# Causal attention from 32-row tiles of fp32r keys and queries held on chip, with the tile of queries outermost

## The diff under test

Scores come from fp32r keys and queries that stay in SBUF. The keys are held as a high part and a rest, and so are the queries, in two copies (by head of a pair, the other head's rows zero). A group's 128 rows are four row tiles of 32 (two heads each); a step of scores covers one tile of queries, 8 heads and two to three blocks of keys. For each block and row tile there are three passes (high by high, high by rest, rest by high), and then one or two bf16 matmuls that subtract the maximum and, on the edge of the diagonal, add the mask; each row tile writes its own PSUM bank. The copy to DRAM and back, the cut in three bf16 parts and the mask on POOL are gone. The maxima run as two row tiles of 64 into two banks. Tile 0 of the queries is now finished for both groups before tile 1, so the output product and the first norm and transform of tile 0 lie among the last steps of attention. The butterflies of the down weights move from DVE to POOL, other copies move between ACT and DVE, and the order lists of all engines are new. The layers behind keep their form. Cut to its core:

```diff
+BLOCKS_OF = (((0, 1), (2, 3, 4), (5, 6, 7)), ((0, 1), (2, 3), (4, 5), (6, 7), (8, 9), (10, 11, 12), (13, 14, 15)))
+STEPS = [(g, t, bs) for t in range(OT) for g in range(G) for bs in BLOCKS_OF[t]]
+OPENS = {(g, t): min(n for n, s in enumerate(STEPS) if s[:2] == (g, t)) for g in range(G) for t in range(OT)}
+CLOSES = {(g, t): max(n for n, s in enumerate(STEPS) if s[:2] == (g, t)) for g in range(G) for t in range(OT)}
+PROB_SLOTS = 3
...
-                def send(u):
-                    n, (kind, c, g) = SPLIT_NO[u], u
-                    sp.wait_ge(sem("parts_done"), n + 1)
-                    dst = scr_q[g] if kind == "q" else scr_k[g, :, :, :, CH * c:CH * c + CH]
-                    sp.dma_start(dst.rearrange("a d h n -> (d h) a n"), parts[:, n % P_SLOTS, :, 0:width(u)]).then_inc(sem(f"stored{n % P_SLOTS}"), 16)
-
-                def stack(u):
-                    n, (kind, c, g) = SPLIT_NO[u], u
-                    sp.wait_ge(sem(f"stored{n % P_SLOTS}"), 16 * (n // P_SLOTS + 1))
-                    heads = slice(GH * g, GH * g + GH)
-                    for block0, part0, count in Q_RUNS if kind == "q" else K_RUNS:
-                        rows = slice(DH * block0, DH * (block0 + count))
-                        if kind == "q":
-                            sp.dma_start(qs[rows, heads, :], scr_q[g, part0:part0 + count].rearrange("a d h n -> (a d) h n")).then_inc(sem(f"q_stacked{g}"), 16)
-                        else:
-                            cols = slice(CH * c, CH * c + CH)
-                            sp.dma_start(ks[rows, heads, cols], scr_k[g, part0:part0 + count, :, :, cols].rearrange("a d h n -> (a d) h n"))\
-                                .then_inc(sem(f"k_stacked{g}{c}"), 16)
...
+                def low_keys(c, g):
+                    wait_for(pool, ("split_k", c, g))
+                    cols = slice(CH * c, CH * c + CH)
+                    nc.gpsimd.tensor_tensor(klo[:, g, cols], whole((c, g)), khi[:, g, cols].bitcast(fp32), ALU.subtract).then_inc(sem("k_low"), 1)
...
-                for n in range(len(SCORES)):
-                    heads, _, nq = qcols(n)
-                    pool.wait_ge(sem("exp_done"), n + 1)
-                    blk = probs[:, SLOT_ORDER[n % PROB_SLOTS], 0:heads * nq].rearrange("p (h q) -> p h q", h=heads)[:, :, 0:QB]
-                    nc.gpsimd.affine_select(out=blk, in_=blk, compare_op=ALU.is_ge, fill=0.0, base=LAST_PLACE,
-                                            pattern=[[0, heads], [CORES, QB]], channel_multiplier=-1).then_inc(sem("masked"), 1)
...
+                def maxima(g, i, k0):
+
+                    o = ("M", g, i, k0)
+                    nk = dict(pieces_of(i))[k0]
+                    free(o)
+                    wait_for(pe, ("spread", g, i // (MBLOCKS // 2)))
+                    pe.wait_ge(sem("k_high"), RANK[("split_k", k0 // CH, g)])
...
+                    for r in range(HALVES):
+                        rows = slice(P // 2 * r, P // 2 * r + P // 2)
+                        last = nc.tensor.matmul(bank(o, r)[:, 0:nk], qspread[rows, g, i, :], khi[rows, g, k0:k0 + nk], start=True, stop=not masked)
+                    if masked:
+                        for r in range(HALVES):
+                            rows = slice(P // 2 * r, P // 2 * r + MQ)
+                            last = nc.tensor.matmul(bank(o, r)[:, nk - SEEN:nk], chosen[rows, :], causal[r][rows, :], start=False, stop=True)
+                    last.then_inc(sem("M"), 1)
...
                 def scores(n):
-                    g, b, head0, _ = SCORES[n]
-                    heads, in_bank, nq = qcols(n)
-                    free_scores(("S", n))
-                    if n % PER_G == 0:
-                        pe.wait_ge(sem(f"q_stacked{g}"), STACK_IN)
-                        name, value = read_of(("T", g, NCH - 1))
-                        pe.wait_ge(sem(name), value)
-                        pe.wait_ge(sem("k_ones"), 32)
-                    if b % TPC == 0 and head0 == GH * g:
-                        pe.wait_ge(sem(f"k_stacked{g}{b // TPC}"), STACK_IN)
-                    for h in range(heads):
-                        at = nq * (h % in_bank)
-                        last = nc.tensor.matmul(bankU[:, score_bank(("S", n)) + h // in_bank, at:at + nq], ks[0:KM, head0 + h, P * b:P * b + P],
-                                                qs[0:KM, head0 + h, QB * b:OWN], start=True, stop=True)
-                    last.then_inc(sem("score_done"), 1)
...
+                    o = ("S", n)
+                    g, t, bs = STEPS[n]
+                    free(o)
+                    wait_for(pe, ("rows", g, t))
+                    wait_for(pe, ("q_low", g))
+                    wait_for(pe, max((("k_low", b // TPC, g) for b in bs), key=lambda u: RANK[u]))
+                    if n == 0:
+                        pe.wait_ge(sem("rows_set"), 2 * R)
+                    for b, at, nq in columns_of(n)[0]:
+                        q0, keys_of = first_query(t, b), slice(P * b, P * b + P)
+                        masked = QB * b >= P * t
+                        for step, (a, c) in enumerate(PASSES):
+                            for r in range(R):
+                                rows = slice(P // R * r, P // R * r + P // R)
+                                nc.tensor.matmul(bank(o, r)[:, at:at + RH * nq], (khi, klo)[a][rows, g, keys_of], qsp[c][rows, g, :, q0:P * t + P],
+                                                 start=(step == 0), stop=False, skip_group_check=True)
+
+                        for left, first, end in ((edge, 0, QB), (None, QB, nq)) if masked else ((None, 0, nq),):
+                            if first == end:
+                                continue
+                            for r in range(R):
+                                rows, h = slice(P // R * r, P // R * r + P // R), RH * (r % (R // HALVES))
+                                dst = bank(o, r)[:, at:at + RH * nq].rearrange("p (h q) -> p h q", h=RH)[:, :, first:end]
+                                last = nc.tensor.matmul(dst, (left[r] if left else ones)[rows, :], mrow[rows, g, h:h + RH, q0 + first:q0 + end],
+                                                        start=False, stop=True, skip_group_check=True)
+                    last.then_inc(sem("S"), 1)
...
-                    nc.scalar.copy(part(u, 0), unit_bank(u)).then_inc(sem("part1_done"), 1)
...
+                def split_queries(g):
+                    src = bank(("q", g))[:, 0:OWN]
+                    wait_for(act, ("q", g))
+                    act.wait_ge(sem("small_in"), 16)
+                    nc.scalar.copy(q32[:, g, :], src).then_inc(sem("q_copied"), 1)
+                    for h in range(RH):
+                        last = nc.scalar.activation(qsp[0][:, g, h, :], src, ACT.Identity, scale=vec("parity", h, 1))
+                    last.then_inc(sem("split_q"), 1)
+
+                def split_keys(c, g):
+                    src = bank(("k", c, g))
+                    wait_for(act, ("k", c, g))
+                    nc.scalar.copy(khi[:, g, CH * c:CH * c + CH], src).then_inc(sem("k_high"), 1)
+                    if split_before((c, g)):
+                        wait_for(act, ("k_low",) + split_before((c, g)))
+                    nc.scalar.copy(whole((c, g)), src).then_inc(sem("split_k"), 1)
+
...
+                def exponential(n, p):
+                    wait_for(act, ("S", n))
+                    if n >= PROB_SLOTS:
+                        wait_for(act, ("V", n - PROB_SLOTS))
+                    width = columns_of(n)[1]
+                    nc.scalar.activation(probs[:, n % PROB_SLOTS, 2 * p:2 * p + 2, 0:width], score_pair(n, p)[:, :, 0:width], ACT.Exp,
+                                         scale=DH ** -0.5).then_inc(sem("exp"), 1)
```

The new orders in one place, PE around the end of tile 0 and the end of attention (`M` a maxima piece, `S` and `V` a step's scores and values, second entry the PSUM banks):

```diff
+    (("S", 11), ("U2", "U3", "U0", "U1")), (("had", 0, 0), ()), (("M", 1, 6, 512), ("M0", "M1")), (("V", 10), ("T0",)),
+    (("S", 12), ("U2", "U3", "U0", "U1")), (("T", 1, 1), ("M0",)), (("V", 11), ("T0",)), (("S", 13), ("U2", "U3", "U0", "U1")), (("V", 12), ("T0",)),
...
+    (("S", 19), ("U2", "U3", "U0", "U1")), (("V", 18), ("T0",)), (("V", 19), ("T0",)), (("up", 0, 0, 0), ("U0",)), (("R", 1, 1), ("T1",)),
```

More of the change, by code:

```diff
@@ L36 @@
 LAST_PLACE = CORES - 1
[L39 to L47, removed]
+R = 4
+RH = GH // R
+HALVES = 2
+HH = GH // HALVES
+MQ = P // HH
+MBLOCKS = OWN // MQ
+SEEN = MQ * CORES
 VW = DH + 1
-STACK_IN = 16 * len(Q_RUNS)
 PASSES = ((0, 0), (0, 1), (1, 0))
@@ L56 @@
 TILES_BEFORE = [0] + [OT + TPC * c for c in range(NCH + 1)]
[L58 to L82, removed]
@@ L85 @@
[L85 to L102, removed]
@@ L146 @@
[L146 to L168, removed]
@@ new lines, with reader @@
+BANKS = dict(PE)
+SEQUENCE = {"PE": [o for o, _ in PE], "DVE": DVE, "ACT": ACTS, "POOL": POOL}
+RANK = {}
+for _ops in SEQUENCE.values():
+    _count = {}
+    for _o in _ops:
+        if _o[0] != "warm":
+            RANK[_o] = _count[_o[0]] = _count.get(_o[0], 0) + 1
```

(135 more changed lines are left out.)

1011 lines of the change are left out of this document (427 added, 584 removed), and 35 rows, old and new, of the table PE.

## The computation

```python
x = x + _L0_attn_a_ref(_layernorm(x, axis=-1), ...)   # 16 heads of 16, causal, 2048 x 2048
x = x + _L0_ffn_ref(_layernorm(x, axis=-1), ...)      # 256 -> 1024 -> 256 with Hadamard transforms
x = x + _L0_attn_b_ref(_layernorm(x, axis=-1), ...)
x = x + _L0_ffn_ref(_layernorm(x, axis=-1), ...)
```

```python
scores = jnp.einsum('bhqd,bhkd->bhqk', q, k) * scale
scores = jnp.where(causal, scores, -jnp.inf)
probs = jax.nn.softmax(scores, axis=-1)
attn = jnp.einsum('bhqk,bhkd->bhqd', probs, v)
return attn.transpose(0, 2, 1, 3).reshape(b, s, D_MODEL) @ w_o
```

## Baseline

| what | value |
|---|---|
| time, median of 3 runs (all runs) | 204.11 us (201.37 to 205.38) |
| profiled execution, its span on the slowest core | 202.8 us |
| spans of the eight cores | 190.5 to 202.8 us |
| PE busy | 175.5 us (87%), 1747 matmuls |
| DVE busy | 134.9 us (67%), 295 instructions |
| ACT busy | 93.7 us (46%), 157 instructions |
| POOL busy | 78.7 us (39%), 118 instructions |
| share of PE in the chain that ended last | 65% |
| moved by DMA | 19.17 MB in 17,060 packets |

### Its profile

The page is one execution under the profiler, slowest core; times in us unless marked ns, Lnnn a source line. Parts: engine busy times, 40 slices in busy tenths (PEclk is TensorE's granted clock), DMA queues, the critical chain, the costliest instruction groups (busy, mean ns, idle before and its releaser), DMA issues.

```text
span 202.8 us, 4429 instructions; the slowest of 8 cores (190.5 to 202.8 us)
## 1 busy us (share of the span) xinstructions
PE 175.5 (87%) x1747; PEld 130.4 (64%) x1747; DVE 134.9 (67%) x295; ACT 93.7 (46%) x157; POOL 78.7 (39%) x118
## 2 busy tenths in 40 slices
PE   4955696989999779089999999949999999889994
PEld 3733584868888556065556755626678898767884
DVE  5273899579887887234878966999356436838242
ACT  2344586374657533054455666845562332123320
POOL 5424567765655831011111575999340101111000
PEclk9996699699999969757999999995599999999999
DMA  4996001558779699999940100000000000000001
GB/s 115 262 288 124 16 3 39 130 143 167 167 160 283 109 244 216 222 178 324 309 145 3 55 3 0 3 0 3 5 3 0 0 3 0 0 0 0 3 2 52
DMA packets 17060, 19.17 MB, mean 95 GB/s; under 512 B 976, under 2 KB 16336, under 8 KB 16784
## 3 DMA queue, kind: packets, MB, share of 16 engines
q1 hardware_dynamic: 16080, 17.83, 36.5%
q10 hardware_dynamic: 960, 1.06, 1.6%
HBM read 14.96 MB, written 3.80 MB: 92 GB/s over the span
## 4 chain that ended last, share of the span: by engine, by line
PE 65%; DVE 13%; DMA 8%; POOL 6%; issue 4%; ACT 2%; SPq 1%; DVEq 0%
PE bankU L762 11%; PE bankT L650 9%; PE bankU L627 9%; DMA xin<-x 8%; PE bankM L587 8%; PE bankM L790 6%; PE bankU L552 5%; PE bankU L565 5%; POOL probs L508 3%; DVE mx L992 3%; DVE xin L980 3%; POOL ug L514 2%; PE bankM L678 2%; PE bankT L780 2%; DVE xT L987 2%
## 5 line engine op out<-in xcount | busy, mean ns | idle before, releaser
L912 ACT ACTIVATE probs<-bankU 128x1024 f32<-128x1024 f32 (+11 forms) x48 | 37.0, 777 | 34.3 <-PE bankU L627 26.3
L992 DVE TENSOR_REDUCE mx<-bankM 128x1 f32<-128x512 f32 (+3 forms) x66 | 38.3, 604 | 19.0 <-PE bankM L587 15.3
L508 POOL TENSOR_SCALAR_AFFINE_SELECT probs<-probs 128x64 f32<-128x64 f32 (+1 forms) x48 | 21.6, 458 | 46.3 <-ACT probs L912 46.3
L627 PE MATMUL bankU<-qs,ks 98*128 98x256 bf16 (+15 forms) x256 | 27.4, 246 | 5.4 <-ACT probs L912 5.2
L587 PE MATMUL bankM<-khigh,qspread 128*128 128x512 f32 (+3 forms) x66 | 28.4, 459 | 2.8 <-DVE mx L992 2.0
L650 PE MATMUL bankT<-probs,v_aug 128*17 128x128 f32 (+7 forms) x768 | 27.3, 262 | 3.2 <-POOL probs L508 3.2
L627 PEld LDWEIGHTS bankU<-qs,ks 98*128 98x128 bf16 x256 | 17.5, 108 | 15.2 <-issue 6.9
L762 PE MATMUL bankU<-ug,oxT 128*128 128x512 f32 x96 | 23.9, 396 | 0.9 <-DVE oxT L1153 0.9
L650 PEld LDWEIGHTS bankT<-probs,v_aug 128*17 128x17 f32 x768 | 14.0, 101 | 11.5 <-issue 5.3
L762 PEld LDWEIGHTS bankU<-ug,oxT 128*128 128x128 f32 x96 | 17.4, 188 | 4.4 <-DVE oxT L1153 1.1
L587 PEld LDWEIGHTS bankM<-khigh,qspread 128*128 128x128 f32 x66 | 13.5, 208 | 8.9 <-DVE mx L992 4.7
(11 more groups left out here) (141 smaller groups left out, 301.5 us busy)
## 6 DMA issues: line engine op xcount, KB each, us to landing
k_parts<-parts SPq DMA_DIRECT2D x8, 384.0 KB, 6.4
ks<-k_parts SPq DMA_DIRECT2D x8, 384.0 KB, 6.8
xin<-x SPq DMA_DIRECT2D x4, 512.0 KB, 13.9
ks<-k_parts SPq DMA_DIRECT2D x8, 256.0 KB, 7.5
ug_raw<-w_ugT SPq DMA_DIRECT2D x2, 1024.0 KB, 12.1
ks<-k_parts SPq DMA_DIRECT2D x8, 128.0 KB, 8.2
dn_raw<-w_dnT SPq DMA_DIRECT2D x1, 768.0 KB, 5.5
gate_row<-gate_rows SPq DMA_DIRECT2D x1, 512.0 KB, 9.1
```

The lines of the kernel that those rows point to most:

```text
L508: nc.gpsimd.affine_select(out=blk, in_=blk, compare_op=ALU.is_ge, fill=0.0, base=LAST_PLACE, pattern=[[0, heads], [CORES, QB]], channel_mu ...
L627: last = nc.tensor.matmul(bankU[:, score_bank(("S", n)) + h // in_bank, at:at + nq], ks[0:KM, head0 + h, P * b:P * b + P], qs[0:KM, head0 ...
L912: nc.scalar.activation(probs[:, SLOT_ORDER[n % PROB_SLOTS], 0:heads * nq].rearrange("p (b x) -> p b x", b=2), bankU[:, bank:bank + 2, 0:in ...
L992: nc.vector.reduce_max(mx[g][:, i, k0 // CH:k0 // CH + 1], m_bank(("M", n))[:, 0:nk], AX.X).then_inc(sem("m_read"), 1)
```

## Forecast, written ahead of the run

The prediction took PE to set the pace, its matmuls being most of the chain that ends last. From 202.8 us it took about 11 us of gains and added 3 us, giving 195 us, with a range of 182 to 214 us.

## Timing with the edit

Change in run time: -3.9%.

The changed kernel takes 194.33 us (median of 4 runs, 193.75 to 196.63) against 204.47 us for the kernel before (4 runs). The ratio is 0.9607, with a 95% interval of 0.95 to 0.9714: it is about 4% faster. Some executions of every kernel run slower than the rest, with part of the cores at a lower clock; the ratios leave these out, so they need not be the quotients of the medians (0.950 here).

The account below looks back on a forecast made before the run.

Parts of the forecast that it names:

- The stall at 80 us behind the transfers goes: At 80.20 us the first steps of scores stand behind transfers to DRAM and back; this 5.51 us stall was to go.
- the low clock of this stretch (0.74): Granted clock of 0.74 during the stall at 80.20 us, named in the forecast beside that stall.
- PE's 2.8 us of idle time behind POOL's masks go: Between 120 and 140 us PE idles 2.8 us while the chain runs over POOL's masks; this was to go.
- The first query tile's output product and norm hide behind the second tile's scores (3 us): Output product and first norm of tile 0 were to hide behind tile 1's scores, put at 3 us.
- the last 47 us keep their length: Layers behind attention, starting at 155.65 of 202.8 us, were expected to keep their length of 47 us.
- The 32-row tiles run side by side: About 880 score matmuls on 32 rows each, four row tiles overlapping, so columns per row tile stay as before.
- the type costs nothing: In the scores, an fp32r matmul of 512 columns takes 228 ns, so fp32r operands were to add no time.
- only 3 us are added: In the scores, weight loads, changes between kinds of tile and starts were to add 3 us by estimate.
- The rival of the forecast: Row tiles overlap only partly: 880 weight loads at 68 ns take 60 us, kernel 225 us; slower by over 2%: 0.26.
- ACT and DVE keep their columns: In attention, ACT's exponentials and DVE's maxima were to cover the same columns as before.

## Review

### Why the time came out as it did

**The main cause is the trip of keys and queries through DRAM.** With that trip alone taken out of the kernel before, so that its scores came from fixed operands, it took 0.950 of its time (0.9425 to 0.9579), and the changed kernel takes 0.961 (0.95 to 0.9714). With a trip of 6.3 MB per core put back into the changed kernel, which then computes on the real data, it took 1.001 of the time before (0.9903 to 1.0109). With the same transfers put back, but into another place in DRAM and with no score waiting for them, the ratio was 0.982 (0.9714 to 0.9934): roughly half of the cost is the traffic and half the wait, as far as these intervals allow a split. The trip hits the cores unequally, and the time is that of the slowest. Before, the spans ran from 190.5 to 202.8 us, though the layers behind attention took the same time on each core; afterwards they ran from 190.0 to 192.1 us; with the trip put back, from 194.3 to 203.6 us.

**On the slow cores more of the cost fits with the clock that they were granted than with the length of the wait.** With the trip put back, PE waited for keys for 1.4 to 3.6 us on the eight cores at about 56 us. From 58 to 72 us five cores were then granted 0.50 to 0.54 of the clock and ended at 200.7 to 203.6 us, and three 0.88 to 0.90 and ended at 194.3 to 196.1 us; all cores of the changed kernel were granted 1.00 there. On the slowest core the wait made the next scores 2.6 us late, and the low clock by an estimate another 6.4 us, of 11.5 us in all. The kernel before looks alike: 0.915 of the clock over 202.8 us on its slowest core, 0.953 over 190.5 us on its fastest, against 0.973 over 192.1 us on the slowest core of the changed kernel. That is 17.2, 9.0 and 5.2 us not granted, an upper estimate of what the clock cost. What makes the clock fall on one core and not on another after waits of the same length, and how traffic costs time when nothing waits for it, was not found.

**The forecast time was right, but its sum was not right in its terms.** It said 195 us, and 194.33 us was measured. Point by point:

- *The stall at 80 us behind the transfers goes (5.5 us).* The mechanism was right and the size was off. The stall seen in one core's chain is only a part of what the trip costs. Taking the trip out of the old kernel gave 0.950 of the time, 10 us. The rest fits with what else the traces show on the slow cores: the last store of key parts was issued at 77.2 us on the slowest core and at 69.5 us on the fastest, and around its stall, from 75 to 90 us, the slowest core was granted 0.73 of the clock, the fastest 1.00. The forecast named the low clock of this stretch (0.74) but gave it no term in its sum. No run separates the late transfers from the clock in the kernel before.
- *PE's 2.8 us of idle time behind POOL's masks go.* This step failed. Without the masks the old kernel took 1.011 of its time (1.0003 to 1.0224), and leaving them out as well as the trip gave 0.952 against 0.950. PE's waits for POOL went, 2.8 us in all, but in their place it stood for 3.0 us behind DVE, which was late with the butterflies of the down weights.
- *The first query tile's output product and norm hide behind the second tile's scores (3 us), and the last 47 us keep their length.* This failed as well. The layers now start without the pause of 4.0 us that lay between the last values (151.67 us) and them (155.65 us), but they take longer: from 140.90 to 192.1 us, 51.2 us instead of 47.1. The second tile's output product now comes at 145.58 us, after three of the first tile's products, and PE then waits for that tile's norm and transform. From the end of the last values to the end of the kernel it was 51.1 us before (151.67 to 202.8) and is 51.2 us now. The latency was moved, and none was saved.
- *The 32-row tiles run side by side, the type costs nothing, and only 3 us are added.* Right in the mechanism: four matmuls of 256 columns start within 0.01 us, the next four 0.11 us later, and 576 of them are busy for 24.6 us, where the 256 of before were busy for 27.4 us. The 3 us themselves can't be told from nothing: the changed kernel lies 0.011 in ratio, 2 us, above the old one without the trip, and the intervals overlap. The rival of the forecast, 60 us of weight loads one after another, did not come about. With two of the three passes left out the kernel took 0.943 instead of 0.961 of the time before, about 3.7 us for 7.3 us of streaming, though at a lower clock (0.89 against 1.00 from 80 to 140 us).
- *ACT and DVE keep their columns.* Nearly: the maxima are busy for 47.3 us (45.8 before), the exponentials for 33.9 us (37.0 before). They have become a limit beside PE, which the forecast did not put in its sum: from 100 to 120 us DVE is busy for 19.2 of 20 us and PE for 17.8. All that is new apart from the missing trip (tiles, passes, orders, masks on PE, butterflies on POOL) comes to nothing measurable: 0.961 with it, 0.950 for the old kernel without the trip, and the intervals overlap.

So three gains of 5.5, 2.8 and 3 us were forecast where one of about 10 us was. The first was about as much too small as the other two were too large, and nothing in the forecast tied these errors to each other: that the time came out right is luck. The sum also started from the profiled span of the kernel before (202.8 us), and on spans the change was 10.7 us (to 192.1) where 8 us were forecast.

The comparison has a limit. The old form without the trip computes with fixed keys and queries of zero, so it is no attention, and no run shows what such operands do to the granted clock; how to feed it exact keys without a trip is what the 32-row tiles solve. They are what makes the gain possible, though not what is faster.

### What to carry to other kernels

Look at all cores before you price a stall on one. Where the same program ends 12 us apart on equal work, compare where the cores come apart and which clock each was granted there: here the trip of on-chip data through DRAM cost about twice the stall that one core's chain showed, and a wait of 2.2 us was followed by 14 us at 0.54 of the clock. Before you count an idle time as a gain, look for the next wait behind it and for the other engine that is late for the same work. Work made ready early saves nothing if the other half of it then becomes the last to arrive.

### What the runs showed that was not expected

- Row tiles of 32 rows with fp32r operands reached the full four-fold overlap in the step shown: 0.11 us from one group of four to the next with 256 columns each, weight loads of 128 columns included.
- 6.3 MB of transfers per core that nothing waits for cost about 2% of the time (ratio 0.982 against 0.961), and its cores ended 5.1 to 8.6 us apart.
- After waits of 1.4 us each, one core was granted 0.50 of the clock from 58 to 72 us and two others 0.89 and 0.90.
- With a trip through DRAM the cores ended 9 to 12 us apart in one execution of the same program (190.5 to 202.8 us before, 194.3 to 203.6 us with a trip put back). Without it they lay 2.1 us apart in the changed kernel and 4.3 us in the old one.
